# A feed-forward and projection phase in three pipeline stages in place of eight

## The edit

The first phase's pipeline has three stages, at lags 0, 1 and 2. In the first, a tile goes from its statistics to the turned and quantised form; in the second, from the feed-forward products to the second norm's scale; in the third, from the normalised tile to its high and low parts, and the v unit of that tile follows in the same step. Several operations that depend on each other across engines are so in one step. Each engine's order inside a step is rewritten to suit. The loop has 26 steps. The halved bias is made by ScalarE and no longer by VectorE, the weight pieces are split in other steps, and the loads are issued in another order. Operations, shapes and their number stay; the work behind the loop stays. The core of the diff:

```diff
-STAT1, SCALE1, QUANT, XQT, SCALED, STAT2, Y, YT, LO = 1, 2, 2, 3, 4, 5, 6, 6, 7
+QUANTISED, X1, Y = 0, 1, 2
...
-    late = LATE_QK + LO + 2
+    late = LATE_QK + Y + 2
     for g in range(N1):
         if has_qk(g):
-            at = late + 2 if g == LATE_QK - TPC + 1 else g + LO + TPC if g < N3 else g + LO + 2
+            at = late + 2 if g == LATE_QK - TPC + 1 else g + Y + TPC if g < N3 else g + Y + 2
             steps.setdefault(at, []).extend([(g, 0), (g, 1)])
     for g in range(N1):
-        at = g + LO + 1 if g < N3 else g + LO + TPC + 1 if g < N3 + 3 else late + 3 + g - N3 - 3
+        at = g + Y if g < N3 else g + Y + TPC + 1 if g < N3 + 3 else late + 3 + g - N3 - 3
...
+    FIRST_PIECE = (0, 0, 4, 5, 6, 8, 10, 11, 12)
+
     def pieces_in_step(t):
-        return PIECES[2 * (t - 2):2 * (t - 1)] if t in (2, 3) else PIECES[t:t + 1] if t >= 4 else []
+        return PIECES[FIRST_PIECE[t]:FIRST_PIECE[t + 1]] if t + 1 < len(FIRST_PIECE) else []
...
         load_x(0)
+        sp.dma_start(w_int, d["ffn_wT"].bitcast(I8).rearrange("(c p) n -> p c n", p=P)).then_inc(ffn_loaded, 16)
+        sp.dma_start(id_f[:], d["identity"]).then_inc(small_loaded, 16)
+        sp.dma_start(ws[:], d["ffn_scale"]).then_inc(ffn_loaded, 16)
+        sp.dma_start(hb[:], d["ffn_bias"]).then_inc(small_loaded, 16)
         load_x(1)
-        sp.dma_start(id_f[:], d["identity"]).then_inc(small_loaded, 16)
-        sp.dma_start(hb[:], d["ffn_bias"]).then_inc(small_loaded, 16)
-        sp.dma_start(w_int, d["ffn_wT"].bitcast(I8).rearrange("(c p) n -> p c n", p=P)).then_inc(ffn_loaded, 16)
-        sp.dma_start(ws[:], d["ffn_scale"]).then_inc(ffn_loaded, 16)
-        for n in range(3):
-            load_weight(n)
-            load_x(2 + n)
+        load_weight(0)
+        load_x(2)
         sp.dma_start(bqk[:], d["bqk"]).then_inc(bias_loaded, 16)
         sp.dma_start(bv[:], d["bv"]).then_inc(bias_loaded, 16)
-        for g in range(5, N1):
+        load_x(3)
+        load_weight(1)
+        load_x(4)
+        load_rope(0)
+        load_x(5)
+        load_weight(2)
+        load_x(6)
+        load_rope(1)
+        for g in range(7, N1):
             load_x(g)
-            if g < 7:
-                load_rope(g - 5)
...
+            if ga is not None:
+                dve.wait_ge(x_loaded[ga], 16)
+                dve.bn_stats(statistic(sm, ga, 0, 6), x_of(ga)).then_inc(stat1, 1)
+                dve.wait_ge(stat1, N_STAT * ga + 1)
+                dve.bn_aggr(statistic(sm, ga, 6, 2), statistic(sm, ga, 0, 6)).then_inc(stat1, 1)
+            if gb is not None:
+                scale_products(dve, gb, p_f[:, gb % 2, :], sm, ws, ft, scale1, ffn, x1_done, ffn_scaled)
+            if ga is not None:
+                normalise_and_scale(dve, ga, x_of(ga), xn, sm, scale1, std1, t1,
+                                    (nothing, low_parts, nothing, nothing))
             else:
+                low_parts()
+            if t == 0:
+                dve.wait_ge(ffn_loaded, 16 * 2)
+                dve.tensor_copy(wf[:], w_int).then_inc(wf_ready, 1)
+            if gb is not None:
+                dve.wait_ge(x1_done, gb + 1)
+                dve.bn_stats(statistic(sm, gb, 16, 6), x_of(gb)).then_inc(n2, 1)
+                dve.wait_ge(n2, N_STAT * gb + 1)
+                dve.bn_aggr(statistic(sm, gb, 22, 2), statistic(sm, gb, 16, 6)).then_inc(n2, 1)
             if len(units) and units[0][1] == 0 and t < LATE:
                 evacuate_rope(units[0][0], 0)
+            if gb is not None:
+                dve.wait_ge(std2, gb + 1)
+                dve.reciprocal(statistic(sm, gb, 24), statistic(sm, gb, 23)).then_inc(y_scaled, 1)
+                dve.wait_ge(y_scaled, 2 * gb + 1)
+                dve.tensor_scalar(statistic(sm, gb, 25), statistic(sm, gb, 22), statistic(sm, gb, 24), -1.0,
                                   ALU.mult, ALU.mult).then_inc(y_scaled, 1)
...
+            ga, gb, gc = tile(t, QUANTISED), tile(t, X1), tile(t, Y)
+            if gc is not None:
+                wait(act, t2, gc)
+                act.wait_ge(y_scaled, 2 * gc + 2)
+                act.activation(y[:], x_of(gc), ACT.Identity, bias=statistic(sm, gc, 25),
+                               scale=statistic(sm, gc, 24)).then_inc(y_done, 1)
+            if ga is not None:
+                deviation(act, ga, sm, stat1, std1)
+            if t == 0:
+                act.wait_ge(small_loaded, 16 * 2)
+                act.activation(hb[:], hb[:], ACT.Copy, scale=0.5).then_inc(hb_ready, 1)
+            if gc is not None:
+                m, cols = gc // TPC, slice(gc % TPC * P, (gc % TPC + 1) * P)
                 if m >= 2:
                     act.wait_ge(unit, units_of_chunks([m - 2], (0, 1, 2)))
+                act.wait_ge(t2, gc + 1)
+                act.activation(yT_hi[:, m % 2, :, cols], p_y[:, gc % 2, :].rearrange("p (c q) -> p c q", c=KC),
                                ACT.Copy).then_inc(hi_done, 1)
             for n, c in pieces_in_step(t):
                 act.wait_ge(w_loaded[n], 16)
                 act.activation(w_parts[n][0][:, c], w_raw[n][:, c], ACT.Copy).then_inc(w_hi_done, 1)
+            for g, n in PROJECTIONS.get(t - 1, []):
+                if n == 0:
+                    rope_hi_part(ROTATED.index(g))
+            if ga is not None:
+                quantise(act, ga, xn, sm, scale1, rounded)
+            if gb is not None:
+                act.wait_ge(n2, N_STAT * gb + 2)
+                act.activation(statistic(sm, gb, 23), statistic(sm, gb, 23), ACT.Sqrt, bias=LN_EPS).then_inc(std2, 1)
+            if ga is not None:
+                copy_xqT(act, ga, p_tq[:, ga % 2, :], xqT, t1, ffn, xqT_done)
...
+            ga, gb = tile(t, QUANTISED), tile(t, X1)
+            if gb is not None:
+                pool.wait_ge(resid, gb + 1)
+                pool.wait_ge(ffn_scaled, gb + 1)
+                pool.tensor_tensor(x_of(gb), x_of(gb), ft[:, gb % 2, :], ALU.add).then_inc(x1_done, 1)
+            if ga is not None:
+                pool.wait_ge(scale1, N_SCALE * ga + 2)
+                pool.tensor_tensor(x_of(ga), x_of(ga), hb[:], ALU.add).then_inc(resid, 1)
+            for n, c in pieces_in_step(t):
+                pool.wait_ge(w_hi_done, KC * n + c + 1)
+                pool.tensor_tensor(w_parts[n][1][:, c], w_raw[n][:, c], w_parts[n][0][:, c],
+                                   ALU.subtract).then_inc(w_split, 1)
...
+                if i == 2 * KC and before_last_terms:
+                    before_last_terms()
...
+            ga, gb, gc = tile(t, QUANTISED), tile(t, X1), tile(t, Y)
             units = list(PROJECTIONS.get(t, []))
+            if gb is not None:
+                if gb == 0:
+                    pe.wait_ge(wf_ready, 1)
+                wait(pe, ffn_scaled, gb - 1)
+                ffn_products(pe, gb, xqT, wf, p_f[:, gb % 2, :], xqT_done, ffn)
+            if gc is not None:
+                wait(pe, lo_done, gc - 1)
+                pe.wait_ge(y_done, gc + 1)
+                for c in range(KC):
+                    mm = pe.transpose(p_y[:, gc % 2, c * P:(c + 1) * P], y[:, c * P:(c + 1) * P], id_f[:])
+                mm.then_inc(t2, 1)
+            for u in units[:-1]:
+                project(*u)
+
+            def turn_rounded():
+                if ga is not None:
+                    wait(pe, xqT_done, ga - 1)
+                    transpose_rounded(pe, ga, xn, p_tq[:, ga % 2, :], id_f, rounded, t1)
+
             if units:
+                project(*units[-1], turn_rounded)
+            else:
+                turn_rounded()
```

More of the change, by code:

```diff
@@ L294, in feed_forward_and_projections @@
     w_hi_done, w_split = S("qkv_weight_hi_done"), S("qkv_weight_split")
-    ready = S("constants_ready")
+    hb_ready, wf_ready = S("half_ffn_bias_ready"), S("ffn_weight_ready")
     x_loaded = [S(f"x_loaded{g}") for g in range(N1)]
@@ L442, in evacuate_v @@
                 dve.wait_ge(bias_loaded, 16 * 2)
-                dve.wait_ge(ready, 2)
+                dve.wait_ge(wf_ready, 1)
             if g % KC == 0:
@@ L459, in _ @@
         for t in range(STEPS):
-            g1, gs, g5, g2, gy, gl = (tile(t, lag) for lag in (STAT1, SCALE1, SCALED, STAT2, Y, LO))
+            ga, gb, gc = tile(t, QUANTISED), tile(t, X1), tile(t, Y)
             units = PROJECTIONS.get(t, [])
[L463 to L478, removed]
             def low_parts():
[L481 to L484, removed]
+                if gc is not None:
+                    c, cols = gc // TPC % 2, slice(gc % TPC * P, (gc % TPC + 1) * P)
+                    dve.wait_ge(hi_done, gc + 1)
+                    dve.tensor_tensor(yT_lo[:, c, :, cols], p_y[:, gc % 2, :].rearrange("p (c q) -> p c q", c=KC),
@@ L485, in low_parts @@
                                       yT_hi[:, c, :, cols], ALU.subtract).then_inc(lo_done, 1)
-            if gs is not None:
-                normalise_and_scale(dve, gs, x_of(gs), xn, sm, scale1, std1, t1,
```

(46 more changed lines are left out.)

## What the kernel has to compute

```python
x = L0_attn_x                                                     # (4, 2048, 512) f32
x = x + 0.5 * ffn(layernorm(x), weight_q, weight_scale, ffn_bias)   # first phase
x = x + attention(layernorm(x), Wq, bq, Wk, bk, Wv, bv, Wo, bo)     # projections and rope: first phase
x = x + 0.5 * ffn(layernorm(x), weight_q, weight_scale, ffn_bias)   # last phase

def ffn(x, weight_q, weight_scale, bias):          # weight_q: int8 (512, 512)
    x_scale = maximum(max(abs(x), axis=-1), 1e-6) / 127.0
    x_q = clip(round(x / x_scale), -128, 127)
    return (x_q @ weight_q.T) * x_scale * weight_scale + bias

def attention(x, ...):                             # 16 heads of 32
    q, k = rope(x @ Wq.T + bq), rope(x @ Wk.T + bk)
    v = x @ Wv.T + bv
    return (softmax(q @ k.T / sqrt(32)) @ v) @ Wo.T + bo
```

## Baseline

| | |
|---|---|
| time, median of 3 | 690.97 us (688.53 to 691.85) |
| profiled execution | 689.33 us, span of its slowest core 687.5 us |
| busy over the span | TensorE 639.0, VectorE 496.6, ScalarE 374.4, GpSimd 529.8 us |
| TensorE matmul records in 0:10, 10:20, ... 50:60 us | 0, 9, 21, 27, 49, 48 |
| the same in 60:80, 80:100, 100:120, 120:140 us | 97, 97, 92, 82 |
| the same in 140:160, 160:180, 180:200 us | 89, 87, 68 |
| DMA share of its 16 engines in 0:10, ... 40:50 us | 0.69, 1.01, 0.98, 0.62, 0.01 |

### Its profile

One profiled execution on the slowest core, in us unless ns is written; L12 is line 12 of the kernel. 1 busy time (PEld: TensorE's weight loads), 2 busy tenths in 40 slices (PEclk: granted clock), 3 DMA queues, 4 the chain that ended last, 5 costly groups with the idle time before them and its releaser, 6 DMA issues. The chain is left out here.

```text
span 687.5 us, 15551 instructions; the slowest of 8 cores (681.5 to 687.5 us)
## 1 busy us (share of the span) xinstructions
PE 639.0 (93%) x4680; PEld 400.4 (58%) x4680; DVE 496.6 (72%) x719; ACT 374.4 (54%) x701; POOL 529.8 (77%) x311
## 2 busy tenths in 40 slices
PE   0789999989999999999999999999999999999875
PEld 0367777768756555555555555555555555455642
DVE  3897678648957778778687787786876867557684
ACT  2564434321157667666676676666766767765222
POOL 1977777916679999999999999898898988921245
PEclk9999999999979999999999999999999999999995
DMA  8910324465570230321302303203023000000012
GB/s 236 304 46 0 123 93 145 173 173 161 176 169 13 60 78 2 78 57 23 79 13 67 79 2 77 60 22 78 19 62 79 2 9 10 3 9 10 0 46 78
DMA packets 24336, 50.10 MB, mean 73 GB/s; under 512 B 4960, under 2 KB 7520, under 8 KB 22816
## 3 DMA queue, kind: packets, MB, share of 16 engines
q1 hardware_dynamic: 24256, 49.11, 25.7%
HBM read 31.79 MB, written 14.68 MB: 68 GB/s over the span
## 5 line engine op out<-in xcount | busy, mean ns | idle before, releaser
L215 DVE TENSOR_REDUCE maxima<-banks 128x1 f32<-128x1024 f32 x234 | 277.3, 1208 | 100.5 <-PE banks L172 100.4
L915 ACT ACTIVATE p_exponentials<-banks 128x512 f32<-128x512 f32 x512 | 277.3, 595 | 131.5 <-PE banks L973 131.0
L950 POOL TENSOR_TENSOR p_exp_sums<-p_exp_sums,p_exponentials 128x1024 f32<-128x1024 f32 x120 | 282.4, 2385 | 1.5 <-ACT p_exponentials L915 0.6
L981 PE MATMUL banks<-p_exponentials,v 128*32 128x256 f32 x2048 | 137.7, 387 | 0.0
L981 PEld LDWEIGHTS banks<-p_exponentials,v 128*32 128x32 f32 x2048 | 53.8, 109 | 68.2 <-issue 46.3
L973 PE MATMUL banks<-rows_of_head 98*128 98x512 f32 x256 | 89.0, 430 | 2.4 <-DVE p_ones L825 2.4
L950 POOL TENSOR_TENSOR p_exp_sums<-p_exponentials 128x1024 f32<-128x1024 f32 x30 | 70.8, 2381 | 25.8 <-ACT p_exponentials L915 25.8
L973 PE MATMUL banks<-p_q_rows,p_k_rows 98*128 98x512 f32 x256 | 87.4, 423 | 1.8 <-ACT p_exponentials L915 1.8
L172 PE MATMUL banks<-p_k_rows,p_q_rows 96*128 96x512 f32 x256 | 72.8, 399 | 0.0
L973 PEld LDWEIGHTS banks<-rows_of_head 98*128 98x128 f32 x256 | 44.6, 194 | 35.1 <-issue 29.4
L973 PEld LDWEIGHTS banks<-p_q_rows,p_k_rows 98*128 98x128 f32 x256 | 43.3, 189 | 35.4 <-issue 30.2
(11 more groups left out here) (132 smaller groups left out, 818.3 us busy)
## 6 DMA issues: line engine op xcount, KB each, us to landing
p_k_rows<-scratch_k SPq DMA_DIRECT2D x24, 256.0 KB, 4.5
rows_of_head<-scratch_k SPq DMA_DIRECT2D x21, 256.0 KB, 4.7
scratch_k<-p_rotated_hi SPq DMA_DIRECT2D x8, 512.0 KB, 3.3
scratch_k<-p_rotated_then_lo SPq DMA_DIRECT2D x8, 512.0 KB, 4.5
p_cos_sin_cos<-in_rope SPq DMA_DIRECT2D x4, 768.0 KB, 9.9
rows_of_head<-scratch_q SPq DMA_DIRECT2D x24, 128.0 KB, 4.7
p_q_rows<-scratch_q SPq DMA_DIRECT2D x24, 128.0 KB, 4.7
x<-in_x SPq DMA_DIRECT2D x8, 256.0 KB, 11.9
```

The lines of the kernel that those rows point to most:

```text
L215: dve.tensor_reduce(mx[:, h % 2, r // 2, r % 2:r % 2 + 1], scores, AX.XY, ALU.max).then_inc(used, 1)
L915: act.activation(ex[:, kt % RING, c * 512:(c + 1) * 512], p_b[:, half % E_BANKS, :], ACT.Exp, scale=SCALE).then_inc(exp_done, 1)
L950: pool.tensor_tensor(dst, first, ex[:, k % RING, :], ALU.add).then_inc(added, 1)
L981: mm = pe.matmul(p_o[c * HD:(c + 1) * HD, :], v_all[:, kt, h * HD:(h + 1) * HD], ex[:, kt % RING, c * QC:(c + 1) * QC], start=(kt == 0), s ...
```

## A guess before measuring

TensorE was taken to bound the first phase's middle, with room only in the fill. Terms: 691 + 1 (fill) + 4 (steps with two or no v unit) + 2 (late units) - 4 = 694 us, range 683 to 703.

## On the chip

The kernel now needs 4.0% more time.

The changed kernel takes 716.74 us (median of 4 runs, 714.09 to 720.72) against 691.41 us for the kernel before: a ratio of 1.0396, 95% interval 1.0362 to 1.0430. The forecast was 694 us, range 683 to 703. The profiled execution took 715.49 us, the span of its slowest core, core 1, is 713.7 us.

The account below looks back on a forecast made before the run.

Parts of the forecast that it names:

- Light steps take 7.8 us: First phase's fill: a light step holds a closed loop for one tile, near 7.8 us, against about 4.5 us before.
- The closed loop: Light step's chain for one tile: scaling, VectorE passes, small operations, quantising, transposes, copy, four products and handovers, near 7.8 us.
- three VectorE passes of 0.68 us: Term of the light step's loop: three VectorE passes of about 0.68 us, beside scaling of the products at 0.74.
- Steps with three units stay bound by TensorE, 10 us: First phase, steps with three units: 48 matmuls in 10 us, still bound by TensorE.
- The five steps with two or no v unit stretch to about 8.5 us: First phase: 36 matmuls, 7.5 us, become about 8.5 us as quantising waits behind rotated high part and GpSimd's chain; plus 4 at most.
- The first matmul comes some 5 us earlier: Start of the first phase: TensorE starts some 5 us earlier, as VectorE no longer waits for bias and weight before the second tile.
- The fill gives back what it wins: within 1 us: First phase's fill: 108 matmuls done at 51.5 us, against about 120 at 53 us in the old kernel; within 1 us.
- the late units: Before the late units, the last tiles run with little beside them: plus 2 us.
- the first head's loads: Before the first scores, the head's loads have one step less ahead: plus 0 to 2 us.
- earlier work at the start: Start of the first phase: earlier work may give back 3 us.

## Looking back

### Why the prediction was wrong

**The main cause.** The kernel became slower, 716.7 us against 691.4. In three stages, a tile's work for one step is a chain over VectorE, ScalarE and TensorE that closes once per step, and the rewritten order put two things into it that had slack in eight stages. VectorE's normalising pass now starts 0.04 us behind GpSimd's addition of the scaled products in most steps, and takes 1.51 us in place of 0.55. And VectorE takes the next tile's statistics, which stand behind the evacuation of the v unit, before it scales products that are already there for 0.85 us. With the addition made to wait for the pass, and nothing else changed, the cores at a mean clock of 0.97 or more need 699.3 us (median of their spans) in place of 710.9; with the statistics moved ahead of the evacuation alone, 704.6; with both, 693.8, where the kernel before has 685.0 to 686.3. So 17 of the 25 us or so are these two links, and with both out and the three stages kept the kernel takes 698.7 and 700.6 us in its two fastest runs of four. The 7.5 us or more that are left were not taken out by any run.

**"Light steps take 7.8 us": wrong, and the largest miss.** Light steps are the five with no projection unit or one v unit beside the tiles' own work. The closed loop was seen, but its sum counted the normalising pass among three VectorE passes of 0.68 us and had neither the next tile's statistics nor the unit's matmuls that stand ahead of the products. In the step from 33.8 to 43.8 us the pass took 1.51 us, the statistics put the scaling off by 0.85 us, and the products started 0.7 us after their input was copied, behind the unit's last four matmuls. Measured were 9.9 us in the mean of four steps, and the start of the first step with three units came at 60.5 us, not 51.5. The long pass could have been read beforehand: in the kernel before, one pass took 1.55 us where it started 0.02 us behind the same addition. With the two links taken out the same four steps take 7.8 us. That this is the forecast's number is luck: it is the mean of one of 10.6 us, in which four of the unit's matmuls take 1.9 to 2.05 us in place of 1.1 to 1.2, and three of 6.9 us.

The Trainium skill, SBUF — State Buffer, "Who interferes with whom", states that VectorE's `tensor_scalar` can take the port pair that it shares with GpSimd, that this is an exclusive lock, and that the one that issues second is blocked fully until the first is through. The trace agrees on who waits: the addition ran its usual 1.26 us and the pass ended after it. By that page's rule the order of start decides. With the addition held back until the pass was through, the pass took 0.55 us; and in the kernel before with its scaling moved right ahead of the pass, where the addition started 0.23 us behind the pass, it was the addition that grew, from 1.28 to 1.46 us, and the pass kept its 0.54 us. A 128x512 maximum on VectorE beside GpSimd's next addition kept its 0.67 us.

**"Steps with three units stay bound by TensorE, 10 us": wrong.** They take 12.0 us, which is 8 us over four steps. In each, TensorE waits about 1.6 us for VectorE to empty a projection's bank, 6.4 us in all. With the addition held back alone that wait is 2.4 us in all, with both links out it is gone and these steps take 10.3 us.

**"The five steps with two or no v unit stretch to about 8.5 us": right in size,** 8.6 us each, and not for the reason given, that quantising stands behind the rotated high part. In the changed kernel the rotated high part is done at 122.40 us of core 1, and ScalarE then waits 0.94 us for VectorE's scale and quantises from 123.35 us. In all five of these steps it is VectorE that comes last. In the kernel without the two links the reason holds: the scale is there at 123.35 us, the rotated high part is done at 123.90, and quantising stands right behind it. There the five steps take 8.5 us in the mean, and 34 matmuls fewer than before are done from 100 to 160 us; no run took this chain out.

**"The first matmul comes some 5 us earlier": right,** 10.4 us and not 16.3. It bought nothing, since the next light steps were twice as long as before, 9.9 against 4.9 us.

**"The fill gives back what it wins: within 1 us": wrong.** The forecast put the start of the sixteenth step at 51.5 + 4 x 10 + 5 x 8.5 = 134 us. It came at 151.5 us, and in the kernel without the two links at 135.2 us. The frame of the sum held; two lengths in it did not. From there to the first scores, through the late units and the first head's loads (forecast as 2 and 0 to 2 us more than before), it was 25.8 and 25.6 us in these two kernels; no run separates these two terms. From the first scores to attention's own loop it is 37.9 us before and 38.0 us after.

**The sum itself.** The text gives back 3 us for earlier work at the start, the sum takes off 4 and leaves out the loads' 0 to 2 us. By its own terms it comes to 695 to 697 us and not 694, which changes nothing of the above.

**The other stage boundary.** Putting the turn one step later, alone, gave 4.9 us (706.0 us by the same cores), and at most 1.4 us beside the two other edits (692.4, of 8 cores that spread over 4.5 us, against 693.8 us). So this boundary is not what the measured loss was made of; the others were not put back. The new order of the loads and of the weight pieces was not tried alone; VectorE waits 3.6 us in all for x in the first 60 us of the changed kernel and 4.9 us in the kernel before, so nothing in the trace charges the loss to the loads.

### What to carry to other kernels

Before stages of a software pipeline are merged, write down the chain that then closes within one step, and put into it everything that stands ahead of each link in its engine's program order, an evacuation above all: a link waits for what is queued in front of it, and not only for its inputs. Look also at what starts on two engines at once behind one result: the addition waited for the scaling, the normalising pass stood right behind it, and holding the less urgent one back by a wait gave 11.6 us. And when the chain is longer than TensorE's work, look at its clock: here it fell after stretches without a matmul, and such steps were 1.4 us longer.

### What was not expected of the hardware

The normalising pass (128x512 in f32) takes 0.55 us alone and 1.51 us when GpSimd's addition of 1.26 us starts 0.04 us ahead of it: it ends 0.29 us after the addition, sooner than a whole pass of 0.55 us would. No idle time shows in the profile, only a longer pass. GpSimd's rotation of a projection does the same to it: in the changed kernel, a pass that starts 0.47 us into a rotation of 1.30 us takes 1.11 us and ends 0.28 us after it.

TensorE's granted clock fell in the light steps, after stretches with no matmul: 0.58 and 0.56 at 38 to 42 us of core 1. The turn then took 1.05 us in place of 0.60 for four, and the unit's last four matmuls 1.90 in place of 1.18 us. These are links of the chain: two light steps with the low clock took 10.0 us each, the next one at full clock 8.6 us (51.9 to 60.5 us). The Trainium skill, TensorE: Matmul & The Clock Gate, "HAM oscillation — how this bites in real kernels", states for a matmul kernel that its wait for a DMA in every round of the loop sends TensorE back to the low clock each round. The trace agrees, here with a wait for a chain over other engines, at a cost of 1.4 us in each step that was caught. In the kernel with both links out the clock stays at 1.00 from 32 to 52 us.
